# Attention on one core: two chunks projected in one chunk's time, and the maxima transposed in bf16

### What is the reference?

```python
def _masa(x, mask_h, mask_w, ...):          # x is (16, 56, 56, 64): 8 heads of 8 channels
    q = x @ q_w + q_b
    k = (x @ k_w + k_b) * SCALE
    v = x @ v_w + v_b
    lepe = _dwconv(v, lepe_w, lepe_b)
    attn_w = softmax(einsum('bhqnd,bhknd->bhnqk', qh, kh) + mask_w, axis=-1)   # along each row
    vw = einsum('bhnqk,bhknd->bhnqd', attn_w, vh)
    attn_h = softmax(einsum('bqwnd,bkwnd->bwnqk', qh, kh) + mask_h, axis=-1)   # along each column
    out = einsum('bwnqk,bknwd->bqwnd', attn_h, vw)
    return (out.reshape(b, h, w, 64) + lepe) @ out_w + out_b
...
x = x + _dwconv(x, pos_w, pos_b)
x = x + _masa(_layernorm(x, ln1_g, ln1_b), ...)
return x + mlp(_layernorm(x, ln2_g, ln2_b))
```

### Which lines change?

In an even chunk all four halves of the next unit (two chunks, two halves each) are projected, in pairs 1 to 4; in the odd chunk the values of both chunks are made, in pairs 1 and 4. SyncE loads both inputs of the next unit in the odd chunk and sends keys and queries in the even one. GpSimd sends the maxima before it spreads the values, and its share of the keys in the even chunk. The maxima tile becomes bf16 with 56 columns instead of 128 in fp32, and its transpose goes through a bf16 identity into a bf16 view of the same PSUM bank.

```diff
...
         self.ident = sb("ident", [128, 128], F32)
+        self.ident_b = sb("ident_b", [128, 128], BF16)
         self.blank = sb("blank", [128, 1], F32)
...
         ordered(self.order, ident, C, 0)
+        done(dve.tensor_copy(self.ident_b[:, :], ident[:, :]))
         done(dve.tensor_copy(self.b_wide[:, :], self.b_c[0:C, :].to_broadcast([C, 128])))
...
         vx = [sb(f"vx{v}", [128, PAIRS * VW], F32) for v in range(4)]
-        mm = [sb(f"mm{u}", [128, 128], F32) for u in range(2)]
+        mm = [sb(f"mm{u}", [128, PAIRS * NH], BF16) for u in range(2)]
         prob = [sb(f"prob{t}", [128, NH, L], F32) for t in range(4)]
...
         rec = [sb(f"rec{u}", [128, PAIRS * NH], F32) for u in range(2)]
-        ident, both, mask_f, mt, bias, bv = setup.ident, setup.both, setup.mask_f, setup.mt, setup.bias, setup.bv
+        ident, ident_b, both, mask_f, mt, bias, bv = setup.ident, setup.ident_b, setup.both, setup.mask_f, setup.mt, setup.bias, setup.bv
         w1, w2, w1v, w2v = setup.w1, setup.w2, setup.w1v, setup.w2v
...
         pj = [al.ps(f"pj{u}", [128, 512], F32) for u in range(2)]
+        turned = s_ps[1][:, :].bitcast(BF16)[0:PAIRS * NH, 0:128]
...
+        def projected(i, v, j):
+
+            c, th = PROJECT_AT.get(j, (None, None))
+            if v % 2 or c is None or not is_there(*chunk(i, v, 4 + c)):
+                return None
+            return (*chunk(i, v, 4 + c), th)
+
+        def valued(i, v, j):
+
+            c = VALUES_AT.get(j)
+            if v % 2 == 0 or c is None:
+                return None
+            n = chunk(i, v, 3 + c)
+            return n if n[0].rows else None
+
         K_SP, K_POOL = range(0, 6), range(6, NH)
...
         MAXIMA_AT = 1
-        PROJECT_AT = (0, 1)
-        VALUES_AT = 5
+        PROJECT_AT = {1: (0, 0), 2: (0, 1), 3: (1, 0), 4: (1, 1)}
+        VALUES_AT = {1: 0, 4: 1}
...
                 queries(i, 1)
+                load_x(Image(1, True), 0)
+                load_x(Image(1, True), 1)
                 store_v(i, 2)
-                load_x(Image(1, True), 0)
             def body(i, v):
                 w = v // 2
-                n3, n4, n5 = chunk(i, v, 3), chunk(i, v, 4), chunk(i, v, 5)
-                if is_there(*n5):
+                n2, n3, n4, n5, n6 = (chunk(i, v, d) for d in (2, 3, 4, 5, 6))
+                if v % 2 == 0:
+                    if is_there(*n2):
+                        keys_twice(n2[0], 1 - w)
+                elif is_there(*n5):
                     load_x(*n5)
...
                             copy_mask_rows(1, half)
-                if v % 2:
-                    if not is_first(i, v):
-                        store_o(*chunk(i, v, -1))
+                if not is_first(i, v):
+                    store_o(*chunk(i, v, -1))
+                if v % 2 == 0:
                     if is_there(*n4):
...
                         queries(n4[0], w)
-                else:
-                    n2 = chunk(i, v, 2)
-                    if is_there(*n2):
-                        keys_twice(n2[0], 1 - w)
-                    if not is_first(i, v):
-                        store_o(*chunk(i, v, -1))
+                elif is_there(*n6):
+                    load_x(*n6)
...
             def body(i, v):
...
                 n1, n3, n4 = chunk(i, v, 1), chunk(i, v, 3), chunk(i, v, 4)
-                if is_there(*n3):
-                    build_vx(*n3)
                 if is_there(*n1):
...
                     fill_max(*n1)
-                if v % 2 and is_there(*n4):
-                    fill_k(pool, n4[0], w, K_POOL, kx_in_sw)
+                if is_there(*n3):
+                    build_vx(*n3)
                 n2 = chunk(i, v, 2)
...
                     fill_q(n2[0], 1 - w)
+                if v % 2 == 0 and is_there(*n4):
+                    fill_k(pool, n4[0], w, K_POOL, kx_in_sw)
...
             def project(i, v, th):
...
                     pe.wait_ge(xt_in[v % 2], dma_count(i, v, 16))
-                    if i.rows:
+                    if i.rows and v % 2 == 0:
                         wait(pe, v_sb, cnt(i, v, 1, 0))
...
             def project_v(i, v):
-                wait(pe, qk_low, cnt(i, v, 2, 1))
+                if v % 2:
+                    wait(pe, v_sb, cnt(i, v, 1, 0))
+                else:
+                    wait(pe, qk_low, cnt(i, v, 2, 3))
                 x = lines(xt[v % 2])
...
             def maxima(i, v):
...
                 wait(pe, max_done, cnt(i, v, 7, 7))
-                pe.transpose(s_ps[1][0:120, 0:128], mm[v % 2][:, 0:120], ident[:, :]).then_inc(mt_done, 1)
+                pe.transpose(turned, mm[v % 2][:, :], ident_b[:, :]).then_inc(mt_done, 1)
             def scores_t(i, v, j):
...
                         project(i, v, th)
+                for v in range(2):
                     project_v(i, v)
...
                         project(i, v, th)
+                for v in range(2, 4):
                     project_v(i, v)
...
             def body(i, v):
-                n1, n2, n4 = chunk(i, v, 1), chunk(i, v, 2), chunk(i, v, 4)
+                n1, n2 = chunk(i, v, 1), chunk(i, v, 2)
                 for j in range(PAIRS):
...
                         scores(*n2, j - (PAIRS - S_EARLY))
-                    if is_there(*n4):
-                        if j in PROJECT_AT:
-                            project(*n4, PROJECT_AT.index(j))
-                        if n4[0].rows and j == VALUES_AT:
-                            project_v(*n4)
+                    if projected(i, v, j):
+                        project(*projected(i, v, j))
+                    if valued(i, v, j):
+                        project_v(*valued(i, v, j))
...
             def negate(i, v):
...
                 wait(act, mt_done, cnt(i, v, 1, 1))
-                act.activation(mneg[v % 2][0:L, :, :], s_ps[1][0:L, 0:128].rearrange("p (r q) -> p r q", q=64)[:, :, 0:L],
+                act.activation(mneg[v % 2][0:L, :, :], turned.rearrange("p (r q) -> p r q", q=64)[:, :, 0:L],
                                ACT.Copy, scale=-1.0).then_inc(neg_done, 1)
...
             def exps(i, v, j):
...
             def body(i, v):
-                n1, n4 = chunk(i, v, 1), chunk(i, v, 4)
+                n1 = chunk(i, v, 1)
                 turn = i.known and i.rows and i.at == B - 1
...
                     exps(i, v, j)
-                    if j in PROJECT_AT and is_there(*n4):
-                        high(*n4, PROJECT_AT.index(j))
+                    if projected(i, v, j):
+                        high(*projected(i, v, j))
                     if j == MAXIMA_AT and is_there(*n1):
...
                         low(i, v, th)
+                for v in range(2):
                     values(i, v)
...
                         low(i, v, th)
+                for v in range(2, 4):
                     values(i, v)
...
             def body(i, v):
-                n1, n2, n4 = chunk(i, v, 1), chunk(i, v, 2), chunk(i, v, 4)
+                n1, n2 = chunk(i, v, 1), chunk(i, v, 2)
                 if i.known and i.rows and i.at == B - 1 and v == 3:
...
                         normalise(*chunk(i, v, -1))
-                    if is_there(*n4):
-                        if j in PROJECT_AT:
-                            low(*n4, PROJECT_AT.index(j))
-                        if j == VALUES_AT and n4[0].rows:
-                            values(*n4)
+                    if projected(i, v, j):
+                        low(*projected(i, v, j))
+                    if valued(i, v, j):
+                        values(*valued(i, v, j))
...
```

### What did one profiled run look like?

One profiled execution on the slowest core, in us unless ns is written; L12 is line 12 of the kernel. 1 busy time (PEld: TensorE's weight loads), 2 busy tenths in 40 slices (PEclk: granted clock), 3 DMA queues, 4 the chain that ended last, 5 costly groups with the idle time before them and its releaser, 6 DMA issues. The chain is left out here.

```text
span 2218.4 us, 89819 instructions
## 1 busy us (share of the span) xinstructions
PE 1953.9 (88%) x34782; PEld 1543.4 (70%) x34782; DVE 1426.3 (64%) x2253; ACT 1242.7 (56%) x2131; POOL 1236.1 (56%) x1867
## 2 busy tenths in 40 slices
PE   8987853899999999998999999999978758399998
PEld 7977841677777777765667676776658758377776
DVE  3378865577677777766666666666642515488886
ACT  3477644455555555554455555555544548488887
POOL 5377865444555554544555544555534425399997
PEclk6698755999999999999999999999988879699999
DMA  7578746777787777777777777777748878466653
GB/s 104 85 162 218 202 131 162 157 171 166 161 175 175 170 167 167 169 173 166 164 174 174 165 166 168 171 176 166 173 85 140 145 150 206 116 137 137 138 135 87
DMA packets 714019, 346.87 MB, mean 156 GB/s; under 512 B 613534, under 2 KB 672670, under 8 KB 713742
## 3 DMA queue, kind: packets, MB, share of 16 engines
q1 hardware_dynamic: 683718, 311.54, 64.6%
q0 software_dynamic: 28864, 30.98, 5.2%
q10 hardware_dynamic: 1160, 0.13, 0.1%
HBM read 105.42 MB, written 102.76 MB: 94 GB/s over the span
## 5 line engine op out<-in xcount | busy, mean ns | idle before, releaser
L861 DVE TENSOR_REDUCE att_mm<-att_s_ps 128x8 f32<-128x448 f32 x896 | 558.1, 623 | 381.6 <-PE att_s_ps L666 380.6
L784 ACT ACTIVATE att_prob<-att_st_ps 128x448 f32<-128x448 f32 x896 | 485.6, 542 | 459.7 <-PE att_st_ps L696 457.8
L709 PEld LDWEIGHTS att_pv_ps<-att_vx,att_prob 128*56 128x56 f32 x14336 | 517.7, 131 | 126.0 <-ACT att_prob L784 3.8
L709 PE MATMUL att_pv_ps<-att_vx,att_prob 128*56 128x18 f32 x14336 | 490.6, 201 | 2.4 <-ACT att_prob L784 2.4
L691 PE MATMUL att_st_ps<-att_mvt,set_both 122*56 122x448 bf16 x1792 | 323.1, 356 | 28.8 <-DMA att_mvt<-att_mneg 27.7
L666 PE MATMUL att_s_ps<-att_kx,att_q_unit 120*56 120x448 bf16 x1792 | 327.3, 362 | 21.1 <-DMA att_q_unit<-att_qk_hi 18.4
L546 POOL COPY att_vx<-att_vf 56x224 f32<-56x224 f32 x512 | 182.2, 386 | 279.1 <-PE att_pv_ps L709 271.3
L696 PE MATMUL att_st_ps<-att_qx,att_k_hi 128*56 128x448 bf16 x1792 | 321.4, 354 | 0.0
L696 PE MATMUL att_st_ps<-att_qx,att_k_lo 128*56 128x448 bf16 x1792 | 319.4, 352 | 0.0
L561 POOL DMA_DIRECT2D att_mvt<-att_mneg x256 | 137.3, 541 | 300.3 <-ACT att_mneg L777 292.9
L552 POOL DMA_DIRECT2D att_qx<-att_q_hilo x512 | 245.0, 486 | 17.2 <-issue 5.9
(11 more groups left out here) (208 smaller groups left out, 3307.3 us busy)
## 6 DMA issues: line engine op xcount, KB each, us to landing
att_xt<-xn_chunks SPq DMA_DIRECT2D x128, 196.0 KB, 3.7
att_k_hi<-att_qk_hi SPq DMA_DIRECT2D x128, 196.0 KB, 3.8
att_k_lo<-att_qk_lo SPq DMA_DIRECT2D x128, 196.0 KB, 4.4
att_qx<-att_q_hilo POOLq DMA_DIRECT2D x512, 49.0 KB, 3.4
pos_x<-in_x_dram SPq DMA_DIRECT2D x128, 105.0 KB, 3.4
lepe_x<-v_scratch SPq DMA_DIRECT2D x128, 105.0 KB, 3.3
x_scratch<-pos_x SPq DMA_DIRECT2D x128, 98.0 KB
xn_chunks<-pos_xrt SPq DMA_DIRECT2D x16, 784.0 KB, 5.2
```

Of the source, the lines that this page charges most:

```text
L709: ins = pe.matmul(pv_ps[v % 2][64 * h:64 * h + L, at:at + 18], prob[t % 4][:, 4 * h + a, :], vx[v][:, VW * j + 36 * a + 18 * h:VW * j + 36 ...
L784: act.activation(prob[t % 4][:, :, :], st_ps[t % 2][:, 0:S8].rearrange("p (s q) -> p s q", q=L), ACT.Exp).then_inc(exp_done, 1)
L861: dve.tensor_reduce(mm[v % 2][:, NH * j:NH * j + NH], s_ps[j % 2][:, 0:S8].rearrange("p (s k) -> p s k", k=L), AX.X, ALU.max).then_inc(max ...
```

### How long did it take before?

| | |
|---|---|
| median of 3 runs (lowest, highest) | 2233.75 us (2229.97, 2234.13) |
| the profiled execution, its own time | 2220.17 us |
| its span on the engines | 2218.4 us |
| TensorE busy (matmul) | 1953.9 us, 88% |
| VectorE busy | 1426.3 us, 64% |
| ScalarE busy | 1242.7 us, 56% |
| GpSimd busy | 1236.1 us, 56% |
| granted TensorE clock, mean of the span | 0.918 |

### What was expected?

TensorE was taken to bound the attention stage. Transpose -26, query-unit waits -11, maxima waits -12 and bunched transfers +5 gave -44 us, taken as -38 us: 2196 us, range 2172 to 2224 us.

### Did it help?

Run time went down by 3.4%.

| | before | after |
|---|---|---|
| median of four runs (lowest, highest), us | 2233.94 (2229.97, 2239.86) | 2154.4 (2148.5, 2157.92) |
| ratio after to before, 95% interval | | 0.9662 (0.9618 to 0.9707) |
| span of the profiled execution, us | 2218.4 | 2156.1 |
| transfer engines' busy share, 400 to 1520 us | 0.75 | 0.78 |

The account below looks back on a forecast made before the run.

Parts of the forecast that it names:

- TensorE bounds the stage: Attention stage: TensorE's two largest waits add up to 36 us in 1,120 us; the other engines mostly wait for it.
- The transpose, forecast at 0.2 us a chunk and 26 us: Maxima transpose on TensorE: 0.06 us in bf16 instead of 0.26 in fp32, in each of 128 chunks.
- The moves, forecast at 18 us net: Moved projections, values and transfers: TensorE's work stays, only waits change, by -11, -12 and +5 us.
- 11 us of waits for query units: TensorE's waits for query units: gone, as units leave almost one and a half chunks before use, formerly under one.
- 12 of 25 us for the maxima: TensorE's waits for the turned maxima: half go, with no projection copy ahead of the odd chunks' negation.
- 5 us against for transfers that bunch in the even chunk: Transfers now bunched in the even chunk: about 5 us set against the gains.
- 6 us off its whole sum: Whole kernel: -44 us taken as -38 us, since waits for transfers tend to come back elsewhere in part.
- keys and units leave after about the fourth pair of the even chunk: Even chunk: keys and units leave after the fourth pair or so, wanted almost one and a half chunks later.
- the maxima leave sooner in odd chunks: Odd chunks: no ScalarE projection copy stands ahead of the negation, and GpSimd sends the maxima once negated.
- The way to the other side: Even-chunk sends delay maxima or next inputs 0.5 us a chunk, 64 us in all: about 2254 us; chance of slower 0.11.

### Why was the prediction wrong: right causes, and the moves worth more than twice the forecast?

**The main cause of the outcome.** The kernel went from 2233.94 to 2154.4 us because two things came together: a bf16 transpose that takes 0.27 us a chunk less of TensorE's time, and keys, query units and maxima that leave early enough for TensorE to wait less for them. With the moves alone (projections, values, keys and loads in their new places, the transpose still in fp32) the kernel took 2185.3 us, 43 us less than the kernel before measured beside it; with the bf16 transpose alone 2218.87 us, 9 us less; behind the moves the same transpose is worth 31 us by the medians and 28 us by the ratios. In the kernel before, a unit's query units landed only 0.75 us (rows) and 0.30 us (columns) ahead of their first use, at the median; in the kernel after it is 5.4 and 4.8 us.

**TensorE bounds the stage, and what leaves its list leaves the time unless a wait takes its place.** Right, both halves. The second half is what the bf16 transpose alone shows: odd chunks shorter by 0.2 to 0.3 us, even chunks longer by 0.3 to 0.55 us, and waits for query units of 36.9 us where they had been 11.0. When SyncE was relieved of two key issues a unit in that kernel, these waits fell to 4.0 us (and 6.4 us for the keys that GpSimd now sent) and the time to 2199.02 us.

**The transpose, forecast at 0.2 us a chunk and 26 us.** Right, and if anything a little low: about 30 us behind the moves, which the noise does not tell from 26, and 0.27 us a chunk by the pairs that hold it. The forecast took the distance from the transpose's start to the next start, 0.26 us, and left 0.06. That distance misses what lies ahead of the transpose: from the last product's start to the transpose's start it is 0.14 us with fp32 and 0.05 us with bf16. In odd chunks 0.36 us went and nothing is left over a plain pair (1.16 for 1.15 us in the columns); in even chunks half of that went, 0.18 us.

**The moves, forecast at 18 us net: the step that failed.** The sum counted 11 us of waits for query units as gone, 12 of 25 us for the maxima, and 5 us against for transfers that bunch in the even chunk. The moves were worth 43 us (38 to 56 us by the interval of the ratio). The kinds of wait were named rightly: those for query units went (11.0 us to none between 400 and 1520 us), those for the maxima fell by 6 us in the kernel after and by 8 with the moves alone, and the one new wait is 3.9 us for the inputs. What was mis-sized is what the waits cost the kernel, and a stretch was left out.

First, the waits were read from one trace, of an execution of 2220.17 us, 13.6 us under the median beside it (2233.75 us). Against that trace the moves alone take 19 us less in the steady rows and columns (chunks 2 to 57 and 68 to 121), about what was forecast. A second trace of the same kernel (2225.03 us) spent 12 us more in the attention, with 42.4 us in these two waits where the first had 35.9; against it the moves alone take 33 us less. Second, the start was left out: from the first projection to the third chunk it takes 60.2 us with the moves alone, and 66.7 and 67.1 us in the two traces of before. Together that is 40 us against the second trace and 26 us against the first. The median of before is higher than either trace; its slower executions were not traced, so the last of the 43 us stays open.

Apart from the moves, the forecast took 6 us off its whole sum because waits tend to return elsewhere, which the 5 us already covered. The moves' 43 us and the transpose's 31 add up to 74 and not 79.5 us, because the kernel before took 2228.03 us beside the moves alone and 2233.94 us in the result.

Two steps on the way were only half right. The forecast had keys and units leave after about the fourth pair of the even chunk. They left later, the units 2.5 us (rows) and 2.9 us (columns) into the odd chunk, at the median, behind six key issues that took 3.67 us of SyncE's time, and were early enough all the same. And it had the maxima leave sooner in odd chunks, which they do, by 1.6 us; but the waits for them changed place more than size. Time above a plain pair at the last pair of a chunk, in the steady chunks, was 21 us in even and 1 us in odd chunks before, and is 4 us in even and 17 us in odd ones after, which now take only 8.9 us (rows) and 8.1 us (columns) at the median.

**The way to the other side, that keys and queries sent in the even chunk hold up the maxima or the next inputs by 0.5 us a chunk.** It did not come in this kernel, but its mechanism is there: with the maxima turned one pair earlier, inputs that stand behind those keys in SyncE's list cost 35.0 us of waits, and the kernel was 27 us slower. Two orders that the forecast did not price keep the gain. With GpSimd spreading the values before it sends the maxima, the kernel took 2212.03 us, 58 us more than after, with 53.3 us of waits for the maxima. With the keys sent in the odd chunk while the projections stay in the even one it took 2306.26 us, in part because the keys there stood behind a load and a store that wait for values.

**What stays open.** Why an even chunk's transpose still takes 0.15 to 0.18 us more than a plain pair while an odd one takes nothing was not tried; the scores behind it are the first of a new unit, with more to wait for, which is an argument and no measurement. The transpose changed its type and its width (56 columns for 120) at once; which of the two its gain comes from was not tried. Loading both inputs ahead of SyncE's stores made the changed kernel 15 us slower (2169.11 us) with waits about as before; of the 9.7 us between the two profiled spans 5.0 lie in the steady chunks, 2.5 at the turn from rows to columns and 1.6 ahead of the attention, and why is not known. Moving these loads to ScalarE's queue gave 2168.91 us, with 33.1 us of waits for the maxima in place of 18.9: the second send of the maxima took 0.9 to 1.1 us longer to land in odd chunks, where an input load now leaves just ahead of it; that the load slows it is likely and was not tried.

### What carries over to other kernels?

When an engine's work is cut, ask of each transfer that it reads how long before its use it lands: where that is a few tenths of a microsecond, the saving turns into a wait, and the two changes have to be made together. Follow the wait to the engine that issues the transfer, since that engine's own list may be what is late: here, turning the maxima one pair earlier made the kernel 27 us slower, and the same edit with two of eight key issues moved from SyncE to GpSimd, or with the inputs issued by ScalarE, made it 26 and 27 us faster (2128.21 and 2127.27 us). Before pricing the removal of waits, compare the time of the profiled execution with the median, and read the waits from more than one trace: here the first trace held 35.9 us of them and the second 42.4 us, and the forecast fitted the first. After an engine's list is reordered, look for the stretch that became short: here the waits for the maxima went to the end of the shortened odd chunks.

### What did the runs show of the hardware?

A bf16 transpose of 128 x 56 in the middle of TensorE's list took nothing measurable in odd chunks: its record is 0.22 us long and the next matmuls start at the same time. In even chunks, ahead of the first scores of a new unit, it took 0.15 to 0.18 us. The fp32 one of 128 x 120 took 0.36 us out of its pair in both. The Trainium skill, "TensorE: Matmul & The Clock Gate", section "Part 4: PE-mode transpose", gives about 275 ns for a bf16 transpose of 128 x 128 in a kernel's context. As the length of one record our 0.22 us for 128 x 56 goes with that; as a price in a busy list it would be too high here (0 and 0.15 to 0.18 us), and the measurement decides.

The convolution ahead of the attention, whose code was not touched, ended between 342.4 and 355.8 us of the span (start of the first projection). It goes with the mean granted clock of the first 340 us, in which stretches at 2.4 GHz and at 1.2 GHz take turns: 0.78 in the trace of after, 0.75 in the first one of before, 0.73 in that of the run that turned the maxima one pair earlier. The lines of before and then of that run (columns stretch, its us, busy us of TensorE, weight loads, VectorE, ScalarE and GpSimd, granted clock, transfer share, GB/s):

```profile
0.00:340.00 340.00, 263.46 (x2106) 257.20 (x2106) 217.46 (x191) 193.64 (x227) 209.53 (x132) 0.75 0.68 153
```

```profile
0.00:340.00 340.00, 270.10 (x2078) 264.44 (x2078) 212.71 (x187) 190.83 (x223) 208.83 (x132) 0.73 0.66 147
```

So some 5 us of the difference between the two profiled spans (2218.4 and 2156.1) belong to that and not to the change.
